# Expert tiles in 128-row blocks: 32 tiles of two blocks, then 7 tiles of one

### Which function is being tuned?

```python
T, D, H, E, K = 4096, 256, 1024, 8, 2
gates = softmax(xf @ Wg.T)
topw, topi = top_k(gates, K)
# the tokens of expert e, in order, are its rows of buf
h = gelu(einsum('ecd,edh->ech', buf, W1) + b1[:, None, :])
y = einsum('ech,ehd->ecd', h, W2) + b2[:, None, :]
out[t] = sum over k of topw[t, k] * y[topi[t, k], place[t, k]]
```

### What does the change do?

Each expert's rows are rounded up to 128 instead of 256. There are at most 71 blocks of 128 rows: 64 of them make 32 tiles of two blocks, and the last 7 are tiles of one block, so the count of tiles is 39 as before. A tile of one block loads the same weights and splits them alike, but has 128 rows: the up product has 128 columns, the down product is made once instead of twice, and turns, activations, row loads and stores are halved. Route now finds for each expert how many double tiles and whether a single one it has, and in which of the two regions a slot lies. The tables of places are 72 columns wide instead of 78. The loop over tiles ends at tile 30, and tiles 31 to 38 are written out.

```diff
 MH = H // P
 CAP = int(round(K * T * 1.05 / E))
 TS = 256
-NTILES = (K * T + E * (TS - 1)) // TS
-SLOTS = NTILES * TS
+BLOCKS = (K * T + E * (P - 1)) // P
+PAIRS = K * T // TS
+SINGLES = BLOCKS - 2 * PAIRS
+NTILES = PAIRS + SINGLES
+SLOTS = BLOCKS * P
+COLS = BLOCKS + BLOCKS % 2
...
-            link(V.tensor_scalar(cnt[:, :], inc[:, :, K * NT - 1], cap, None, ALU.min))
-
-            link(V.tensor_tensor(cmp[:, :, :], wide(cnt[:, :], MAXT), iota[:, E:E + MAXT].unsqueeze(1).to_broadcast([P, E, MAXT]), ALU.is_gt))
-            link(V.tensor_reduce(nt[:, :], cmp[:, :, :], AX.X, ALU.add))
-            link(V.memset(base[:, :], 1.0))
-            link(V.tensor_tensor_scan(end[:, :], base[:, :], nt[:, :], 0.0, ALU.mult, ALU.add))
-            link(V.tensor_tensor(base[:, :], end[:, :], nt[:, :], ALU.subtract))
-            link(V.tensor_scalar(base[:, :], base[:, :], float(TS), None, ALU.mult))
+            link(V.tensor_scalar(cnt2[:, 0, :], inc[:, :, K * NT - 1], cap, None, ALU.min))
+            link(V.tensor_scalar(cnt2[:, 1, :], inc[:, :, K * NT - 1], cap, float(P), ALU.min, ALU.subtract))
+
+            steps = iota[:, E:E + MAXT].unsqueeze(1).to_broadcast([P, 2 * E, MAXT])
+            link(V.tensor_tensor(cmp[:, :, :, :].rearrange("p a e m -> p (a e) m"), wide(cnt2[:, :, :].rearrange("p a e -> p (a e)"), MAXT), steps, ALU.is_gt))
+            link(V.tensor_reduce(nt[:, :, :], cmp[:, :, :, :], AX.X, ALU.add))
+            pairs, odd = nt[:, 1, :], nt[:, 0, :]
+            link(V.tensor_tensor(odd, odd, pairs, ALU.subtract))
+            link(V.memset(more[:, :, :], 1.0))
+            link(V.memset(more[:, :, 0:1], 0.0))
+            link(V.tensor_tensor_scan(end[:, :, :].rearrange("p a e -> p (a e)"), more[:, :, :].rearrange("p a e -> p (a e)"),
+                                      nt[:, :, :].rearrange("p a e -> p (a e)"), 0.0, ALU.mult, ALU.add))
+            link(V.tensor_tensor(base[:, :, :], end[:, :, :], nt[:, :, :], ALU.subtract))
+
+            link(V.tensor_scalar(first[:, :], end[:, 1, E - 1:E], 2.0, 2.0 * PAIRS, ALU.mult, ALU.max))
+            lone_at, pair_at = base[:, 0, :], base[:, 1, :]
+            link(V.tensor_scalar(lone_at, lone_at, first[:, 0:1], None, ALU.add))
+            link(V.tensor_scalar(turn_at[:, :], lone_at, float(BLOCKS), -float(BLOCKS - 2 * PAIRS + 2), ALU.is_ge, ALU.mult))
+            link(V.tensor_tensor(lone_at, lone_at, turn_at[:, :], ALU.add))
+            link(V.tensor_tensor(jump[:, :], pair_at, pairs, ALU.add))
+            link(V.scalar_tensor_tensor(jump[:, :], jump[:, :], -2.0, lone_at, ALU.mult, ALU.add))
+            link(V.tensor_scalar(jump[:, :], jump[:, :], float(P), None, ALU.mult))
+            link(V.tensor_scalar(turn_at[:, :], pairs, float(TS), None, ALU.mult))
+            link(V.tensor_scalar(pair_at, pair_at, float(TS), None, ALU.mult))
+
             tiles = iota[:, 24:24 + NTILES].unsqueeze(2).to_broadcast([P, NTILES, E])
-            link(V.tensor_tensor(own[:, :, :], end[:, :].unsqueeze(1).to_broadcast([P, NTILES, E]), tiles, ALU.is_le))
+            link(V.tensor_tensor(own[:, :, :], end[:, 1, :].unsqueeze(1).to_broadcast([P, NTILES, E]), tiles, ALU.is_le))
             link(V.tensor_reduce(ownf[:, :], own[:, :, :], AX.X, ALU.add))
+            link(V.tensor_scalar(lone[:, :], iota[:, P + 2 * PAIRS:P + BLOCKS], first[:, 0:1], None, ALU.subtract))
+            link(V.tensor_tensor(own1[:, :, :], end[:, 0, :].unsqueeze(1).to_broadcast([P, SINGLES, E]), wide(lone[:, :]), ALU.is_le))
+            link(V.tensor_reduce(own1f[:, :], own1[:, :, :], AX.X, ALU.add))
+            tail = ownf[:, PAIRS:]
+            link(V.scalar_tensor_tensor(tail, tail, float(E), tail, ALU.is_lt, ALU.mult))
+            link(V.tensor_tensor(tail, tail, own1f[:, :], ALU.add))
             link(V.tensor_scalar(keep["owner"][:, :], ownf[:, :], float(E - 1), None, ALU.min))
             hotc = hot[:, :, :, :].rearrange("p e k j -> p e (k j)")
             link(V.tensor_tensor(tot[:, :, :], rank[:, :, :], hotc, ALU.mult))
             link(V.tensor_reduce(rk[:, :], tot[:, :, :].rearrange("p e c -> p c e"), AX.X, ALU.add))
-            link(V.tensor_tensor(tot[:, :, :], hotc, wide(base[:, :], K * NT), ALU.mult))
+            link(V.tensor_tensor(tot[:, :, :], rank[:, :, :], wide(turn_at[:, :], K * NT), ALU.is_ge))
+            link(V.tensor_tensor(tot[:, :, :], tot[:, :, :], wide(jump[:, :], K * NT), ALU.mult))
+            link(V.tensor_tensor(tot[:, :, :], tot[:, :, :], wide(pair_at, K * NT), ALU.add))
+            link(V.tensor_tensor(tot[:, :, :], tot[:, :, :], hotc, ALU.mult))
             link(V.tensor_reduce(slot[:, :], tot[:, :, :].rearrange("p e c -> p c e"), AX.X, ALU.add))
             link(V.tensor_tensor(slot[:, :], slot[:, :], rk[:, :], ALU.add))
...
-        ybuf = io[f"ybuf{ly}"].rearrange("(t s p) d -> t p s d", s=SB, p=P)
-
-        def one(ap, t):
-            return ap[t] if isinstance(t, int) else ap[bass.ds(t, 1)].rearrange("o p s d -> (o p) s d")
+        pair_out = io[f"ybuf{ly}"][0:PAIRS * TS].rearrange("(t s p) d -> t p s d", s=SB, p=P)
+        lone_out = io[f"ybuf{ly}"][PAIRS * TS:].rearrange("(t s p) d -> t p s d", s=1, p=P)
+
+        def lone(t):
+
+            return isinstance(t, int) and t >= PAIRS
+
+        def blocks(t):
+            return 1 if lone(t) else SB
+
+        def rows_of(t):
+            return blocks(t) * P
+
+        def one(t):
+            if lone(t):
+                return lone_out[t - PAIRS]
+            return pair_out[t] if isinstance(t, int) else pair_out[bass.ds(t, 1)].rearrange("o p s d -> (o p) s d")
+
+        def rows_in(t, par, rd):
+
+            if not lone(t):
+                return x_in[par].at(rd)
+            return x_in[par].per * (PAIRS // 2) + 16 * (rd + 1 - PAIRS // 2)
         def tiles(eng, body):
             for t in range(3):
                 body(t, t % 2, t // 2)
-            with eng.Fori(1, (NTILES - 2) // 2) as i:
+            with eng.Fori(1, (PAIRS - 2) // 2) as i:
                 body(i * 2 + 1, 1, i)
                 body(i * 2 + 2, 0, i + 1)
-            for t in range(1 + 2 * ((NTILES - 2) // 2), NTILES):
+            for t in range(1 + 2 * ((PAIRS - 2) // 2), NTILES):
                 body(t, t % 2, t // 2)
...
-                for s in range(SB):
-                    c = t * SB + s
+                for s in range(blocks(t)):
+                    c = 2 * PAIRS + t - PAIRS if lone(t) else t * SB + s
...
-                nc.scalar.activation(xTs[par][:, HI], tp[par][:, :, :], ACT.Copy).then_inc(x_hi.sem, 1)
+                n = rows_of(t)
+                nc.scalar.activation(xTs[par][:, HI, :, 0:n], tp[par][:, :, 0:n], ACT.Copy).then_inc(x_hi.sem, 1)
...
-                act.dma_start(one(ybuf, t), y[par][:, :, :]).then_inc(y_out[par].sem, 16)
+                act.dma_start(one(t), y[par][:, 0:blocks(t), :]).then_inc(y_out[par].sem, 16)
...
-                        ins = nc.scalar.activation(hid[par][:, 2 * i + m, :], hp[i][:, m, :], ACT.Gelu,
+                        ins = nc.scalar.activation(hid[par][:, 2 * i + m, 0:rows_of(t)], hp[i][:, m, 0:rows_of(t)], ACT.Gelu,
...
-                    nc.scalar.activation(hids[par][:, HI, 2 * i:2 * i + 2, :], hid[par][:, 2 * i:2 * i + 2, :], ACT.Copy).then_inc(h_hi.sem, 1)
+                    nc.scalar.activation(hids[par][:, HI, 2 * i:2 * i + 2, 0:rows_of(t)], hid[par][:, 2 * i:2 * i + 2, 0:rows_of(t)], ACT.Copy).then_inc(h_hi.sem, 1)
...
-                V.tensor_tensor(xTs[par][:, LO], tp[par][:, :, :], xTs[par][:, HI].bitcast(F32), ALU.subtract).then_inc(x_lo.sem, 1)
+                n = rows_of(t)
+                V.tensor_tensor(xTs[par][:, LO, :, 0:n], tp[par][:, :, 0:n], xTs[par][:, HI, :, 0:n].bitcast(F32), ALU.subtract).then_inc(x_lo.sem, 1)
...
-                V.tensor_tensor(y[par][:, :, :], yp[par][:, :, :], b2[par][:, :].unsqueeze(1).to_broadcast([P, SB, D]),
+                n = blocks(t)
+                V.tensor_tensor(y[par][:, 0:n, :], yp[par][:, 0:n, :], b2[par][:, :].unsqueeze(1).to_broadcast([P, n, D]),
...
-                pe.wait_ge(x_in[par].sem, x_in[par].at(rd))
+                pe.wait_ge(x_in[par].sem, rows_in(t, par, rd))
...
-                for s in range(SB):
+                for s in range(blocks(t)):
...
-                        mm = product(hp[i][:, m % 2, :], [(lambda s, k=k: w1s[par][:, s, k, m * P:(m + 1) * P],
-                                                           lambda s, k=k: xTs[par][:, s, k, :]) for k in range(KD)])
+                        mm = product(hp[i][:, m % 2, 0:rows_of(t)], [(lambda s, k=k: w1s[par][:, s, k, m * P:(m + 1) * P],
+                                                           lambda s, k=k: xTs[par][:, s, k, 0:rows_of(t)]) for k in range(KD)])
...
-                for s in range(SB):
+                for s in range(blocks(t)):
...
-    iota[:, 24:24 + NTILES] = np.arange(NTILES)
+    iota[:, 24:24 + PAIRS] = np.arange(PAIRS)
```

(28 more changed lines are left out.)

### Where does the old version spend its time?

The page is one execution under the profiler, slowest core; times in us unless marked ns, Lnnn a source line. Parts: engine busy times, 40 slices in busy tenths (PEclk is TensorE's granted clock), DMA queues, the critical chain, the costliest instruction groups (busy, mean ns, idle before and its releaser), DMA issues. The chain is left out here.

```text
span 3214.2 us, 36160 instructions
## 1 busy us (share of the span) xinstructions
PE 2630.9 (82%) x12152; PEld 1732.2 (54%) x12152; DVE 2440.5 (76%) x2295; ACT 1481.2 (46%) x2212; POOL 1057.8 (33%) x625
## 2 busy tenths in 40 slices
PE   5879889897988665699999459989889749999970
PEld 2334334343433222599999424444444339999970
DVE  1399999999999996677777467888877566777755
ACT  1554454445454331288888422131311018888850
POOL 0155555556555563422222311121000032222216
PEclk8999999899999887699999779999999859999995
DMA  3244456444545542377676511020101016767656
GB/s 107 60 132 142 129 142 151 125 146 127 149 129 141 146 130 82 112 241 236 229 234 231 173 55 46 19 73 8 58 0 39 13 64 224 233 233 232 238 162 189
DMA packets 285779, 432.28 MB, mean 134 GB/s; under 512 B 28592, under 2 KB 186544, under 8 KB 285696
## 3 DMA queue, kind: packets, MB, share of 16 engines
q1 hardware_dynamic: 250848, 373.60, 39.0%
q0 software_dynamic: 13632, 37.24, 3.4%
q10 hardware_dynamic: 21216, 20.45, 1.8%
HBM read 385.02 MB, written 46.20 MB: 134 GB/s over the span
## 5 line engine op out<-in xcount | busy, mean ns | idle before, releaser
L548 POOL TENSOR_TENSOR mam_w<-mam_w,mam_bc 128x1024 f32<-128x1024 f32 x256 | 601.1, 2348 | 587.2 <-DVE mam_wp L447 587.2
L574 PE MATMUL mam_yacc<-mam_w,keep_ident 128*128 128x512 f32 x1024 | 529.1, 643 | 146.3 <-POOL mam_w L548 132.9
L453 DVE TENSOR_TENSOR_SCAN mam_w<-mam_dA,mam_wp 128x1024 f32<-128x1024 f32 x256 | 585.5, 2287 | 38.1 <-ACT mam_dA L359 8.8
L1502 PE MATMUL mix_bank<-mix_prod,keep_ident 128*128 128x512 f32 x1024 | 465.9, 613 | 77.5 <-DVE mix_prod L1383 42.0
L1035 PE MATMUL ex_hp<-ex_xTs,ex_w1s 128*128 128x256 f32 x3744 | 461.7, 282 | 11.6 <-issue 7.8
L1035 PEld LDWEIGHTS ex_hp<-ex_xTs,ex_w1s 128*128 128x128 f32 x3744 | 453.8, 191 | 12.8 <-issue 8.2
L1035 PE MATMUL ex_yp<-ex_w2s,ex_hids 128*128 128x256 f32 x3744 | 458.7, 282 | 0.7 <-DVE ex_w2s L995 0.7
L1035 PEld LDWEIGHTS ex_yp<-ex_w2s,ex_hids 128*128 128x128 f32 x3744 | 444.8, 189 | 1.1 <-DVE ex_w2s L995 1.1
L574 PEld LDWEIGHTS mam_yacc<-mam_w,keep_ident 128*128 128x128 f32 x1024 | 191.1, 199 | 442.2 <-POOL mam_w L548 239.3
L925 POOL DMA_INDIRECT ex_xin<-s_h,keep_source x156 | 197.2, 1264 | 674.7 <-PE ex_tp L1045 645.2
L359 ACT ACTIVATE mam_dA<-mam_delta,mam_a_neg 128x511 f32<-128x511 f32 x512 | 332.8, 711 | 165.5 <-DVE mam_w L453 164.7
(11 more groups left out here) (220 smaller groups left out, 2671.2 us busy)
## 6 DMA issues: line engine op xcount, KB each, us to landing
ex_w<-in_w SPq DMA_DIRECT2D x156, 1024.0 KB, 6.0
mam_bc<-s_bc SPq DMA_DIRECT2D x256, 512.0 KB, 4.7
s_ybuf<-ex_y ACTq DMA_DIRECT2D x78, 256.0 KB, 3.9
ex_b<-in_b SPq DMA_DIRECT2D x78, 128.0 KB, 5.8
mam_x<-in_x SPq DMA_DIRECT2D x8, 512.0 KB, 6.4
mam_xres<-in_x SPq DMA_DIRECT2D x8, 512.0 KB, 7.5
mam_rep<-s_modrow SPq DMA_DIRECT2D x8, 512.0 KB, 8.2
s_x<-mam_x SPq DMA_DIRECT2D x8, 512.0 KB, 5.7
```

Of the source, the lines that this page charges most:

```text
L453: nc.vector.tensor_tensor_scan(w[q % 4][:, :, :].rearrange("p m t -> p (m t)"), dA[q % 4][:, :, :].rearrange("p m t -> p (m t)"), wp[:, :, ...
L548: nc.gpsimd.tensor_tensor(w[q % 4][:, :, :], w[q % 4][:, :, :], cn, ALU.mult).then_inc(hc_ok.sem, 1)
L574: ins = nc.tensor.matmul(yacc[:, m, :], ident[:, :], w[q % 4][:, m, :], start=fresh, stop=(q % NS == NS - 1))
L1502: mm = nc.tensor.matmul(bank[:, b0 + i, :], ident[:, :], prod[n % 4][:, 512 * i:512 * (i + 1)], start=a, stop=z)
```

### How long did it take before?

| what | value |
|---|---|
| median of 3 executions | 3216.71 us (3214.51 to 3226.32) |
| profiled execution, its own time | 3216.36 us |
| its span in the profile | 3214.2 us |
| TensorE busy | 2630.9 us, 82% |
| VectorE, ScalarE, GpSimd busy | 2440.5, 1481.2, 1057.8 us |
| up products, 128x256 out, mean of one | 282 ns (x3744, both layers) |
| down products, 128x256 out, mean of one | 282 ns (x3744) |
| weight transfers | x156, 1024 KB each, median 6.0 us from issue to landing |
| up products from first to last | 1337.9 us (layer 0) to 3103.7 us (layer 1) |

### What happened to the run time?

The kernel needs nearly the same time, 0.4% less.

The changed kernel takes 3207.96 us, median of 9 executions (3203.19 to 3213.04), beside 3218.88 us for the kernel before (9 executions, 3214.51 to 3226.32). The ratio is 0.996 with a 95% interval of 0.9951 to 0.9969: 11 us or 0.3 to 0.5% faster. The forecast was 3187 us in a range of 3170 to 3204.

A forecast was written before the change was run, and what follows sets the result against it. TensorE was taken to bound whole tiles and ScalarE half tiles, with waits and transfers added. From 3217 us, 42 saved in the expert stages and 12 added by route gave 3187 us, range 3170 to 3204.

The forecast's parts named there:

- Whole tiles are set by TensorE, 11.7 us each: Both expert stages: TensorE sets the pace, with 100 products of 117 ns in a tile, 11.7 us.
- A half tile needs 6.5 to 8.5 us of TensorE, 60 to 110 ns an up product: Half tiles on TensorE: down products halve, 2.8 us less; 48 up products stay at 60 to 110 ns; 6.5 to 8.5 us.
- ScalarE becomes the limit, about 8 us: Half tiles: ScalarE saves 1.9 us of 9.8 us a tile and, at about 8 us, becomes the limit.
- With waits between engines and 2.3 MB of transfers, 9.0 us a half tile, 21 us a layer: Half tiles: engine waits and transfers needing 260 GB/s make 9.0 us each; 19 us a layer saved, plus 2.
- The gain of 21 us a layer with weights in time: Expert stages: seven half tiles save 19 us a layer, the shorter last down product another 2; 42 us for both.
- the 7 x 2.7 us: Seven half tiles of each layer save 2.7 us each, 19 us a layer.
- the 2 us more for the last one: End of each expert stage: the shorter last down product saves another 2 us a layer.
- Route costs 6 us a layer: Route's serial VectorE chain gains three operations of 0.69 us and about fourteen like 0.22 us, plus gaps: 6 us a layer.
- The strongest way to the other side, 3229 us for half tiles that take as long as whole ones: Half tiles gain nothing, as narrow products cost the same or weights come no faster: 3229 us; chance of slower 0.05.

### Why was the prediction wrong?

The kernel became 11 us faster (3218.88 to 3207.96 us), where 30 were forecast. The main cause: the weights of the half tiles come too late, because their loads are issued too late. The issuing engine sends w1, b1, w2 and b2 of a tile in one fixed order and waits before each until its buffer is free, so w1 stands behind the waits of b2 and w2, though its own buffer has been free for 7.6 us (w1 of tile 36 in layer 1: free at 3048.60, sent at 3056.19). Whole tiles of 11.75 us had room for that, half tiles of 8.4 us have not. The transfers themselves were little slower: the w1 of tile 36 landed 7.0 us after its issue, where 6.5 us was usual in the whole tiles of the same trace. With the bias on its own semaphore and w1 issued ahead of the other loads, and nothing else changed, the kernel took 3190.26 us, 26.9 less than the kernel before (ratio 0.9905, 0.9884 to 0.9925), which is close to the forecast time of 3187. Every byte was still moved. The lead is what counts, and it can be won from the other end too: with the loads issued as late as in the changed kernel, the bias on its own semaphore, and only half of each weight matrix loaded for the half tiles, w1 landed within 4.9 us and the kernel took 3185.65 us. The Trainium skill, "DMA: Bandwidth & Descriptors", section "Anatomy of one DMA — SWDGE (gpsimd) path", says that the engines which move data wait on no semaphore, and that a wait happens on the issuing sequencer before dispatch; the trace agrees: in layer 1 the w1 of tile 36 went out 6.0 us after the start of tile 34's up product where it stood behind the other loads, and 1.4 us before that start where it went first.

A late w1 holds up more than itself. Its split stands in ScalarE's order ahead of six of the eight Gelus of the tile before and of the copy of the next rows, so for tile 36 of layer 1 the low part of w1 was ready at 3069.31 us, the rows at 3070.67, and TensorE started at 3070.77. No run moved the split back in ScalarE's order.

Point by point:

- *Whole tiles are set by TensorE, 11.7 us each.* Right.
- *A half tile needs 6.5 to 8.5 us of TensorE, 60 to 110 ns an up product.* At the dear end: 110.6 ns a product and 8.4 us a tile. (The forecast's own terms add up to 5.9 to 8.3 us.) With 64 and 192 columns a product took 110.0 and 111.3 ns, with 256 it takes 117.9, so half the columns save 6%, and nearly all of the saving is the halved down product. The Trainium skill, "TensorE: Matmul & The Clock Gate", section "LDWEIGHTS (loading the stationary operand)", gives P / 1.2 ns for a load of P columns, by which 107 ns is an estimate for 128, and its section "Weight-path perf modes — Fast Weight Load (FWL) and DoubleRow" leaves FP32 out of the faster load. The 110 ns of this trace lie near that figure; as no run changed the operand, none shows that its load is the floor.
- *ScalarE becomes the limit, about 8 us.* Its saving was right (357 ns for a Gelu of 128 columns instead of 465), the limit was not: at 8.4 us a tile TensorE was still the busier engine, 41.70 of 41.70 us, with ScalarE at 37.90, among the half tiles of layer 0 in the kernel with w1 issued early.
- *With waits between engines and 2.3 MB of transfers, 9.0 us a half tile, 21 us a layer.* **This step failed.** From tile 33 to tile 38 the half tiles started 10.2 us apart in layer 0 and 10.3 in layer 1. The gain over the seven tiles was 9.2 and 11.7 us instead of 21. With w1 issued early it was 19.8 and 21.2 us. The forecast looked at bytes per second, 260 GB/s above the 237 seen, and added a margin; the queues can carry more, 290 GB/s in a stretch of 15 us. Its 2.3 MB are short, too: a whole tile moves 237 GB/s x 11.7 us = 2.8 MB, and 128 rows of 1 KB less in and out leave 2.5 MB, an estimate, or 279 GB/s at 9.0 us. What wasn't looked at was when each load may be issued and how long before its use.
- *The gain of 21 us a layer with weights in time.* The total came out, its parts didn't, so that is partly luck. The half tiles took 8.4 us and not 9.0, which is 4 us a layer more. Against that, each of the seven tiles' halved down products is already in the 7 x 2.7 us, so the 2 us more for the last one were counted twice; and TensorE waited 2.5 us before that last product, where it had waited 0.34.
- *A term that was missing: the clock.* After the gap of 2.57 us (layer 0) and 3.70 us (layer 1) in TensorE's work the granted clock fell from 1.00, 2.4 GHz, to 0.56 and 0.50 in the mean of the next 48 up products, that is to 1.2 GHz for nearly all of them, and they took 9.46 and 10.47 us instead of 5.47: 4 and 5 us, more than the gap itself. With the weights on time, by an early issue or by half the bytes, it stayed at 1.00 through all the up products of the half tiles.
- *Route costs 6 us a layer.* The serial chain grew by 5.4 and 6.1 us, as forecast; the loop behind it gave 1.7 back, since its tables have 72 columns instead of 78. Route grew by 3.7 and 4.4 us, 8.1 in all instead of 12. With the seven tiles worked at full width, so that only the cost was left, the kernel took 8.9 us more than before (ratio 1.0027, 1.0016 to 1.0038).
- *The strongest way to the other side, 3229 us for half tiles that take as long as whole ones.* The seven tiles at full width are in effect that kernel, and took 3231.48 us beside 3222.61; both its causes were half true, narrow products hardly cheaper and weights late, yet the halved down product came through.

By the two traces, 20.9 us from the seven tiles less 8.1 of route is 12.8, beside 10.9 between the medians and 8.0 between the two spans. The rest isn't settled. In the trace before, the work ahead of route 0 ended 1.3 us earlier (1280.94 and 1282.29 us), and the second mixer, untouched by the change, lasted 788.9 us before and 793.1 after (its products 613 and 618 ns in the mean). With the change in place and the up products of the half tiles over 64 columns it lasted 788.1 us, and 791.8 to 793.6 in the traces of the five other kernels, one of which kept whole-width tiles. So neither length belongs to the change or to half tiles alone; no run tells what sets it.

W1 was not issued early without the bias's own semaphore, so how much of the 26.9 us each of the two needs isn't known. The semaphore alone gave 3204.38 us, not told apart from the changed kernel, and shortened the work on the seven tiles from 78.6 and 76.4 us to 76.2 and 75.8; both together gave 68.1 and 66.9.

### What carries over to other kernels?

When tiles get shorter, take every load that must be there and write down when it may be issued, in the order of its issuing engine, and when it is first used; a shorter tile eats that lead first, and bytes per second don't show it. Put a load whose buffer is free early ahead of those that wait longer. Halving the columns of a product, from 256 to 128, saved 7 of 118 ns here, where each product has a fresh 128x128 operand; halve the number of products. And price a gap in TensorE's work with the slow clock that may follow it.

### What did the runs show of the hardware?

- A float32r product with a fresh 128x128 operand took 110.0, 110.6, 111.3 and 117.9 ns a step with 64, 128, 192 and 256 columns at full clock.
- The granted clock fell without any wait when the up products had 64 columns (0.63 to 0.98 in stretches in which TensorE was busy all the time). With 128 columns it held 1.00 while there were no gaps.
- A gap of 2.2 to 2.6 us in TensorE's work was sometimes followed by the slow clock and sometimes not. With 128 columns, the 48 up products after gaps of 2.52, 2.57 and 3.70 us took 8.65, 9.46 and 10.47 us, and after one of 1.63 us 5.55; with 192 columns they took 7.21 us after 2.17 us and 5.58, the full-clock time, after 2.44. The last down product, after a gap of 2.5 to 2.6 us, took 4.31 us in layer 0 and 3.10 in layer 1 of one and the same execution. The 64- and the 192-column kernel ran once each.
- Beside full compute the queues carried 290 GB/s at a share of 0.93 over 15 us, in the kernel with w1 issued early; its 1 MB loads of w1 for the half tiles landed 6.0 to 8.2 us after their issue, where 6.5 us was usual for w1 in the whole tiles of the changed kernel.
